# Conv 2's fifth knot turned into a unit-weight product, and its bias moved into the attention

**Trace summary.** How to read it: one execution, slowest core, us unless ns; L and a number is a source line. 1 busy time by engine, 2 the same in 40 slices (tenths; PEclk the granted TensorE clock), 3 DMA queues, 4 the chain that set the end, 5 groups by cost and what they waited for, 6 DMA issues and landing times.

```text
span 1746.8 us, 33764 instructions
## 1 busy us (share of the span) xinstructions
PE 1471.2 (84%) x7834; PEld 1002.3 (57%) x7834; DVE 1395.1 (80%) x2704; ACT 731.8 (42%) x1840; POOL 1225.4 (70%) x1207
## 2 busy tenths in 40 slices
PE   3978888888888879999999999997777777777673
PEld 2856666666666656777777777774444333333332
DVE  6259999999999957988888888885776666666664
ACT  3533333333333353333333333335554555555553
POOL 5027777777777757777777777743677777777776
PEclk8989999999999979999999999997998999998998
DMA  8994444444445435878787777863333233323330
GB/s 136 160 121 107 105 106 110 105 107 107 110 104 108 98 91 155 213 215 216 213 212 209 208 209 211 208 177 82 78 70 70 69 70 70 72 71 66 73 72 18
DMA packets 451934, 218.45 MB, mean 125 GB/s; under 512 B 306089, under 2 KB 432058, under 8 KB 451896
## 3 DMA queue, kind: packets, MB, share of 16 engines
q1 hardware_dynamic: 355584, 138.37, 31.1%
q0 software_dynamic: 44864, 65.52, 17.6%
q10 hardware_dynamic: 51448, 14.14, 6.4%
HBM read 128.08 MB, written 92.64 MB: 126 GB/s over the span
## 4 chain that ended last, share of the span: by engine, by line
PE 34%; POOL 9%; issue 8%; ACT 5%; DVE 4%; DMA 4%; POOLq 0%; DVEq 0%; ACTq 0%; SPq 0%
PE bank L1016 17%; POOL gath L610 5%; POOL out_dram L617 4%; PE bank L1009 3%; PE bank L1146 3%; DMA gath<-M,gidx 2%; PE bank L1077 2%; PE bank L1060 2%; PE bank L1165 1%; DVE arena L1636 1%; PE bank L1049 1%; PE bank L1038 1%; PE bank L1069 1%; DVE arena L1624 1%; ACT arena L915 1%
## 5 line engine op out<-in xcount | busy, mean ns | idle before, releaser
L1016 PE MATMUL bank<-Wk,arena 128*128 128x320 f32 (+1 forms) x2352 | 652.8, 460 | 56.9 <-ACT arena L786 56.9
L610 POOL DMA_INDIRECT gath<-T,gidx x392 | 397.6, 1014 | 121.5 <-issue 117.6
L1016 PEld LDWEIGHTS bank<-Wk,arena 128*128 128x128 f32 (+1 forms) x2352 | 328.2, 189 | 262.0 <-issue 145.5
L786 ACT ACTIVATE arena<-bank 128x256 f32<-128x256 f32 (+1 forms) x392 | 169.7, 433 | 349.7 <-PE bank L1009 349.6
L610 POOL DMA_INDIRECT gath<-in_x_dram,gidx x196 | 194.7, 993 | 141.8 <-ACT gidx L706 83.3
L610 POOL DMA_INDIRECT gath<-M,gidx x196 | 211.1, 1077 | 108.6 <-issue 54.5
L617 POOL DMA_INDIRECT T<-srow,sidx x196 | 206.7, 1055 | 69.6 <-issue 59.4
L617 POOL DMA_INDIRECT out_dram<-srow,sidx x196 | 199.7, 1019 | 61.4 <-issue 60.8
L1425 DVE TENSOR_TENSOR arena<-bank,A 128x320 f32<-128x320 f32 x392 | 190.9, 487 | 57.7 <-PE bank L1016 53.6
L1009 PE MATMUL bank<-ident,arena 128*128 128x128 f32 x980 | 171.7, 274 | 12.4 <-DVE arena L1405 12.4
L1009 PEld LDWEIGHTS bank<-ident,arena 128*128 128x128 f32 x980 | 124.1, 141 | 43.4 <-issue 12.6
(11 more groups left out here) (212 smaller groups left out, 2685.9 us busy)
## 6 DMA issues: line engine op xcount, KB each, us to landing
T<-arena SPq DMA_DIRECT2D x96, 272.0 KB, 3.9
arena<-T SPq DMA_DIRECT2D x48, 544.0 KB, 5.5
T<-zero ACTq DMA_DIRECT2D x1, 13281.2 KB, 100.9
B<-arena SPq DMA_DIRECT2D x49, 256.0 KB, 3.3
arena<-B SPq DMA_DIRECT2D x49, 256.0 KB, 3.7
arena<-in_x_dram SPq DMA_DIRECT2D x48, 256.0 KB, 4.0
out_dram<-arena SPq DMA_DIRECT2D x48, 256.0 KB
begins_cut<-begins_d SPq DMA_DIRECT2D x49, 128.5 KB, 3.4
```

Source lines behind the costliest of these rows:

```text
L610: pool.indirect_dma_start(out=gath[slot][:, j, k, 0:width], out_offset=None, in_=table, in_offset=bass.IndirectOffsetOnAxis(gidx[slot][:, ...
L786: act.activation(ZT[j // 2][:, first:first + chunks, :], bank[j % 2][:, 0:chunks * P], ACT.Relu)\
L1016: return pe.matmul(bank[2 + r][:, 0:KO], ZT[q][rows, chunk, :], Wk[n - 1][rows, weights].rearrange("p k o -> p (k o)"), start=start, stop= ...
```

**Timings so far.**

| | before |
|---|---|
| time, median of 3 runs | 1747.36 us (1746.79 to 1749.2) |
| the profiled execution: its time, its span | 1748.64 us, 1746.8 us |
| mean granted TensorE clock | 0.955 |
| busy share PE, DVE, ACT, POOL | 84%, 80%, 42%, 70% |
| conv 2 (900 to 1000 us): PE, DVE, ACT, POOL busy of 100 us | 100.00, 88.50, 35.20, 77.15 |
| granted TensorE clock there | 1.00 |
| DMA there | 213 GB/s, mean share of the engines 0.81 |

**Reference program.**

```python
def spline_conv(x, edge_index, pseudo, W, root, bias):
    xk = jnp.einsum('ni,kio->nko', x, W)            # W: (25, 64, 64)
    v = pseudo * (K - 1); bot = jnp.floor(v); frac = v - bot
    for s0 in (0, 1):
        for s1 in (0, 1):
            b0 = frac[:, 0] if s0 else 1.0 - frac[:, 0]
            b1 = frac[:, 1] if s1 else 1.0 - frac[:, 1]
            idx = clip(bot[:, 0] + s0, 0, K - 1) + K * clip(bot[:, 1] + s1, 0, K - 1)
            msg = msg + (b0 * b1)[:, None] * xk[src, idx]
    agg = segment_max(msg, dst); agg = where(isfinite(agg), agg, 0)
    return agg + x @ root + bias

h = relu(layernorm(x))
c1 = relu(spline_conv(h, ..., W1, root1, bias1))
x = x + spline_conv(c1, ..., W2, root2, bias2)      # conv 2
h = relu(layernorm(x))
logits = (h @ A1)[dst] - (h @ A2)[src] + d          # d: a small MLP of edge_attr_3
a = segment_softmax(logits, dst)
x = x + segment_sum(a * ((h @ A3)[src] + d), dst)
```

**Modification.** Since the hat weights sum to 1, the sum over five knots of w_k (x W_k) equals the sum over four knots of w_k (x (W_k - W_last)) plus x W_last. In conv 2 VectorE now spreads over four knots, and the fifth product takes the ends' turned source rows (`ehT`), whose turn and evacuation move one step ahead; the rows are laid out by end first, so that two source tiles lie in one turned block. The weights are made once, ahead of conv 2. Bias 2 is no longer added in `base_out`; the attention adds it when it evacuates the turned rows (`XR`) and to the values (`weigh_values`), whose weights sum to 1.

```diff
@@ -543,7 +545,7 @@
                 if (g + 1).within(G):
                     load_ends(t, g + 1)
                 if g.within(G):
-                    wait(sp, t["base"], g, "out")
+                    wait(sp, t["base"], g)
                     sp.sem_inc(sp_gate, 1)
                     sp.dma_start(B2[bass.ds(g.from_end(G, EG), EG)].rearrange("(t p) c -> p t c", p=P),
                                  be[g.parity]).then_inc(t["bstore"][g.parity], 16)
...
@@ -601,6 +603,8 @@
                 pool.dma_start(Wqk[0:C, q, :], a["L1_gnn_W1"]).then_inc(s_w, 16)
                 pool.dma_start(Wqk[C:P, q, :], a["L1_gnn_W2"]).then_inc(s_w, 16)
                 pool.dma_start(Wv[C:P, q, :], a["L1_gnn_W3"]).then_inc(s_w, 16)
+                pool.dma_start(bias2_col[C * q:C * q + C, :], a["L0_gnn_bias2"].rearrange("(c a) -> c a", a=1))\
+                    .then_inc(s_w, 16)
             third_bound = pool.to_reg(3 * N - 1)
             out_bound = pool.to_reg(N - 1)
...
@@ -650,7 +654,7 @@
                 n = g + 3
                 if n.within(G):
                     wait(pool, t["gidx"], n, "dst")
-                    wait(pool, t["base"], n - SLOTS, "acc")
+                    wait(pool, t["base"], n - SLOTS)
                     wait(pool, t["idx"], n - SLOTS)
                     pool.sem_inc(pool_gate, 1)
                     gather(n.slot(SLOTS), T1n, 0, ROW, t["gathered"])
...
@@ -782,7 +786,7 @@
                         wait(act, s["turn"], g, f"t{j}")
-                        first, chunks = (0, 2) if j % 2 == 0 else (2, 3)
+                        first, chunks = (0, 2) if j % 2 == 0 else (2, 3 if n == 1 else 2)
                         act.activation(ZT[j // 2][:, first:first + chunks, :], bank[j % 2][:, 0:chunks * P], ACT.Relu)\
                             .then_inc(s["zt"].sem, 1)
...
@@ -798,9 +802,6 @@
                         act.activation(srow[e.slot(SLOTS)][:, :, C], back_tiles_of(rowI, e), ACT.Copy)\
                             .then_inc(s["rowid"].sem, 1)
                     if n == 2 and g.within(G):
-                        wait(act, s["et"], g)
-                        wait(act, s["er"], g - 1)
-                        act.activation(ehT[:, :], bank[6][:, :], ACT.Relu).then_inc(s["ets"].sem, 1)
                         wait_fill(act, s["nload"], g, 16)
                         wait(act, s["npe"], g - 1, "nt")
                         act.activation(nh[:, :, :], nt[g.parity][:, :, 0:C], ACT.Copy).then_inc(s["xn"].sem, 1)
...
@@ -840,6 +841,11 @@
                         act.activation(jst[:, 4, :], jst[:, 2, :], ACT.Sqrt).then_inc(s["root"].sem, 1)
                     if (g + 1).within(G):
                         evacuate(g + 1, 0)
+                        if n == 2:
+                            wait(act, s["et"], g + 1)
+                            wait(act, s["er"], g)
+                            wait(act, s["prod"], g, "m3")
+                            act.activation(ehT[:, :], bank[6][:, :], ACT.Relu).then_inc(s["ets"].sem, 1)
                         evacuate(g + 1, 1)
                 each(act, step, 3, 2, ahead=3)
...
@@ -890,7 +896,7 @@
                     e = g + 1
                     wait(act, at["xt"], e)
                     wait(act, at["ce"], e - 1)
-                    act.activation(XR[:, :], bank[0][:, :], ACT.Copy).then_inc(at["xr"].sem, 1)
+                    act.activation(XR[:, :], bank[0][:, :], ACT.Identity, bias=bias2_col[:, :]).then_inc(at["xr"].sem, 1)
                 if (g + 3).within(G, SLOTS):
                     copy_gidx(g + 3)
                 if g.within(G):
...
@@ -1012,23 +1018,33 @@
                 def product_pair(g, q, between=None):
-                    def part(r, chunk, weights, rows, start, stop):
-                        return pe.matmul(bank[2 + r][:, 0:KO], ZT[q][rows, chunk, :],
+                    def part(r, stationary, weights, rows, start, stop):
+                        return pe.matmul(bank[2 + r][:, 0:KO], stationary[rows],
                                          Wk[n - 1][rows, weights].rearrange("p k o -> p (k o)"), start=start, stop=stop)
                     whole, low, high = slice(0, P), slice(0, C), slice(C, P)
+                    if n == 1:
+                        knots_0, shared, knots_1 = (0, 1), ZT[q][:, 2, :], (3, 4)
+                    else:
+                        knots_0, shared, knots_1 = (0, 1), ehT[:, q * P:q * P + P], (2, 3)
                     wait(pe, s["zt"], g, f"zt{2 * q}")
                     wait(pe, s["comb"], g - 1 if q == 0 else g, "v2" if q == 0 else "v0")
-                    part(0, 0, 0, whole, True, False)
-                    part(0, 1, 1, whole, False, False)
-                    wait(pe, s["zt"], g, f"zt{2 * q + 1}")
+                    for k in (0, 1):
+                        part(0, ZT[q][:, knots_0[k], :], k, whole, k == 0, False)
+                    if n == 1:
+                        wait(pe, s["zt"], g, f"zt{2 * q + 1}")
+                    else:
+                        wait(pe, s["ets"], g)
                     wait(pe, s["comb"], g - 1 if q == 0 else g, "v3" if q == 0 else "v1")
-                    part(0, 2, 2, low, False, True).then_inc(s["prod"].sem, 1)
-                    part(1, 2, 2, high, True, False)
+                    part(0, shared, 2, low, False, True).then_inc(s["prod"].sem, 1)
+                    part(1, shared, 2, high, True, False)
                     if between:
                         between()
-                    part(1, 3, 0, whole, False, False)
-                    part(1, 4, 1, whole, False, True).then_inc(s["prod"].sem, 1)
+                    if n == 2:
+                        wait(pe, s["zt"], g, f"zt{2 * q + 1}")
+                    for k in (0, 1):
+                        mm = part(1, ZT[q][:, knots_1[k], :], k, whole, False, k == 1)
+                    mm.then_inc(s["prod"].sem, 1)
                 def turn_messages(e):
                     wait(pe, s["comb"], e, "msg")
...
@@ -1055,7 +1071,7 @@
                     if n == 1:
                         wait(pe, s["out"], g - 1, "out")
                     else:
-                        wait(pe, s["base"], g, "acc")
+                        wait(pe, s["base"], g)
                     for q in range(4):
                         mm = pe.matmul(bank[7][:, q * P:q * P + P], nhT[:, q * P:q * P + P], root[n - 1][:, :],
                                        start=True, stop=True)
...
@@ -1094,8 +1110,6 @@
                     if g.within(G):
                         product_pair(g, 0, back)
-                        if n == 2:
-                            turn_ends(g)
                         turn_z(g, 2)
                     else:
                         back()
...
@@ -1111,6 +1125,8 @@
                     if g.within(G):
                         product_pair(g, 1)
                     if (g + 1).within(G):
+                        if n == 2:
+                            turn_ends(g + 1)
                         turn_z(g + 1, 1)
                     if g.within(G):
                         node_roots(g)
...
@@ -1125,6 +1141,7 @@
             for name in ("comb", "row", "out"):
                 end_of(pe, cs[1][name])
             end_of(pe, m2["norm"], LAST_PASS[0][1])
+            pe.wait_ge(s_unit, 1)
             conv(2)
             last_pass(*LAST_PASS[1])
             for name in ("comb", "row", "out"):
...
@@ -1382,13 +1399,14 @@
                     wait_fill(dve, s["gathered"], g, 32 * TPG)
                     wait(dve, s["et"], g - 2)
                     wait(dve, s["z"], g - 2, "z3")
-                    rows = gath[g.slot(SLOTS)].rearrange("p t e c -> p (t e) c")
-                    V_.tensor_tensor((lnc, lnq)[g.parity][:, :, :], rows[:, :, 0:C], rows[:, :, U:U + C], ALU.add)\
+                    rows = gath[g.slot(SLOTS)].rearrange("p t e c -> p e t c")
+                    V_.tensor_tensor((lnc, lnq)[g.parity].rearrange("p (e t) c -> p e t c", e=2),
+                                     rows[:, :, :, 0:C], rows[:, :, :, U:U + C], ALU.add)\
                         .then_inc(s["h"].sem, 1)
                 def spread_z(g, j):
-                    knots_of = slice(0, K) if j % 2 == 0 else slice(K - 1, KR)
+                    knots_of = slice(0, K - 1) if n == 2 else slice(0, K) if j % 2 == 0 else slice(K - 1, KR)
                     if n == 1:
                         wait(dve, s["a0r"], g)
                         w = a0r[:, j, knots_of]
...
@@ -1400,11 +1418,12 @@
                         i = g.parity * TPG + j
                         row = lnc[:, i:i + 1, :]
                     else:
-                        row = (lnc, lnq)[g.parity][:, 2 * j:2 * j + 1, :]
-                    at_ = j % 2 * KO
-                    V_.tensor_tensor(Z[g.parity][:, j // 2, at_:at_ + KO].rearrange("p (k c) -> p k c", c=C),
-                                     row.broadcast_to([P, K, C]),
```

(29 more changed lines are left out.)

**Effect.** The kernel needs nearly the same time, 0.38% less.

| | before | changed |
|---|---|---|
| time, median of 6 runs | 1747.65 us (1744.55 to 1749.2) | 1740.71 us (1738.94 to 1742.74) |
| ratio, 95% interval | | 0.9962 (0.9951 to 0.9972) |
| span of the profiled execution | 1746.8 us | 1739.8 us |

A forecast was written before the change was run, and what follows sets the result against it. Conv 2 was taken as bound by TensorE (10.61 us a group) and GpSimd's gathers (10.60); 0.22 us less over 49 groups makes 10.8 us, some 9 to 10 remaining: 1738.2 us, 8 in 10 between 1734.0 and 1745.0.

The forecast's parts named there:

- The main cause: TensorE in conv 2: four chunks turned instead of five per product pair, 0.22 us a group less, 10.8 us over 49 groups.
- The step that failed: GpSimd's gathers in conv 2, 10.60 us a group, shed about 0.2 us through the bias addition's removal and shorter spreads.
- the surplus that the forecast gave to the bias addition: Conv 2 gathers beyond 10.0 us a group: stretched where VectorE works SBUF to SBUF; one overlapping the bias addition took 1.15 us.
- the sum: TensorE's saving in conv 2, 0.22 us a group, 10.8 us over 49 groups; some 9 to 10 us remain.
- The small terms: Weight subtraction ahead of conv 2, hidden while first gathers land; bias within two attention instructions, priced at nothing.
- The extra order of work: On TensorE in conv 2: the ends' turn and its ReLU move a step ahead, hidden by two products and node roots.
- The rival: Conv 2 gathers' surplus has another cause, GpSimd keeps 10.6 us a group, TensorE waits, 1747 us; within 0.2% had chance 0.14.

**Why the prediction held, and which of its steps did not.**

The forecast was 1738.2 us, between 1734.0 and 1745.0; the kernel took 1740.71 us (before 1747.65). The forecast gain was sized a third too high: some 9 to 10 us, where the medians differ by 6.9.

**The main cause, as forecast.** The fifth knot's chunks are no longer turned: two 128-column turns of 0.11 us less for each group of 512 edges. A group of conv 2 took 10.39 us in the chain of waits instead of 10.61, and TensorE was 100.00 us busy of 100 before and after. It was TensorE that set this pace: with the knots' part of the change alone (four chunks turned, bias 2 still added in conv 2) the groups took 10.39 us as well and the kernel 0.9975 of before (0.9957 to 0.9993), and with the bias' part alone (bias 2 moved, five chunks turned) they took 10.67 us and the kernel 1.0012 of before (1.0002 to 1.0021).

**The step that failed: that the gathers had no time to give, and that the bias addition had to go for them to follow.** The forecast took two engines that both never pause, TensorE at 10.61 us a group and GpSimd at 10.60, for two equal limits. It let the gathers follow only because the bias addition's removal, and besides it the shorter spreads over the knots, would give them 0.2 us a group. With that addition alone taken out, the gathers did get faster, 10.40 us a group, but their last one then ended 12.4 us before its rows were used and nothing was gained. With the addition kept and the chunks gone, the gathers followed to 10.39 us a group all the same. VectorE's spreads were shorter in that kernel too, so it refutes the need for the addition's removal and leaves open what the spreads gave.

In each kernel in which TensorE led, but the one with the bias alone moved, the gathers' mean period came out within 0.02 us of TensorE's. The reason that fits is that a gather is stretched by what VectorE does at the gather's start, so that how much the gathers stretch depends on how the two lists stand to each other. Three traces show the first half of this from 660 to 1150 us: those of the kernel before, of the changed one and of the one with the addition kept and the chunks gone. Of 735 gathers that started while VectorE was at no operation from SBUF to SBUF, one took 1.05 us or more. Of 307 that started under such an operation with over 0.25 us of it still to come, 242 did, up to 1.45 us, and in most cases ended 0.8 us after it. So the surplus that the forecast gave to the bias addition hangs on the moment and not on the instruction: of the gathers from 850 to 1050 us that overlapped that addition by 0.3 us or more, all 18 took 1.05 us or more in the kernel before, and none of 16 took over 1.0 us in the kernel that kept the addition. That the stretch settles where the periods agree was read from the traces and not isolated. The Trainium skill says in its page "GPSIMD Engine Reference" (section 8, Key points) that GpSimd shares its SBUF interfaces with VectorE and contends with its instructions of two SBUF inputs; the traces agree, with the limit that such an instruction that began later in a gather left it under 1.0 us in 311 of 321 cases.

**How near the other limit was.** With half of the node root products left out, 0.44 us less for TensorE, a group took 10.21 us and not the 9.95 of TensorE's own work (10.39 less 0.44), and VectorE waited for gathered rows in every group, 1.1 to 1.8 us from the tenth on. So this change used 0.22 us of the roughly 0.4 us (10.61 less 10.21) that the gathers allow in conv 2, measured with the bias addition gone and the spreads over four knots. In the changed kernel TensorE leads by little: its last gather ended 1.9 us before the first use of its rows, and with half of the node root products left out, where VectorE does wait, it was 1.6 to 2.3 us from the tenth group on.

**What the sum left out: the two ends of conv 2.** 0.22 us times 49 groups supposes that all groups run at TensorE's pace. Over the first ten groups the gathers lead in both kernels (VectorE waits for the gathers' DMA in front of eight of them before, of all ten after), and these took 104.6 us before and 105.6 after: nothing gained. At the other end, the load of the last group's 106 partitions of node rows is used by ScalarE some 14 us after its issue (1155.40 to 1169.64), where full loads of 128 partitions land in 5.5. TensorE waits longer for it in the changed kernel, 2.51 us instead of 1.73: it is through with its work ahead 12.5 us after the issue and not 12.9, and the load itself took 14.2 us and not 13.9. Behind the shorter pause the granted clock had stayed at 1.00; behind the longer one it stood at 0.50 (1.2 GHz) for 2.9 us, and twelve product records took 4.66 us instead of 3.25. The length of the pause does not decide this alone: with the knots' part of the change alone TensorE paused 2.57 us at the same place, the clock stayed at 1.00 and the twelve took 3.26 us. The stretch from the last group's first use of its rows to the attention's first gather grew from 33.03 to 34.82 us. With the load issued in two parts it took 30.64 us in the changed kernel, which then ran in 1734.96 us, some 4 us less when each is measured against the kernel before beside it (0.9938 where it was 0.9962), and 31.10 us in the kernel before, which gained 0.7 us in the medians (0.9979 to 1.0002 of itself unsplit). Between these two the change is worth some 9.3 us (6 to 13): that is near what the forecast had summed, and too wide to tell it from the 6.9 us measured without the split.

The Trainium skill says in "DMA: Bandwidth & Descriptors" (section "Why a DMA increments its semaphore by 16 and not by 1") that a transfer runs on the largest number of engines, up to 16, that divides the outermost dimension of both its sides; by this rule an estimate is 2 engines for 106 partitions and 16 for 96. The late landing and its cure agree with that: from 1158.5 to 1162 us, with the load of 106 partitions under way, the mean busy share of the 16 engines was 0.14 at 43 GB/s, where two of sixteen make 0.125, and from 1158 to 1160 us it was 0.79 with the split and 0.14 without.

**The small terms.** The subtraction of weights took 0.82 us at 652.72, and VectorE then still waited 3.07 us for the first gathered rows: hidden, as forecast. The bias in the attention made ScalarE's evacuation 687 ns instead of 597 and VectorE's product 757 instead of 691; the attention took 550.0 us against 550.3, and over all profiles 548.2 to 550.2 us in the four with the bias there and 546.1 to 551.3 in the three without it. So no price shows, within a spread of some 5 us that hides one of that size. The extra order of work, the ends' turn a step ahead, cost no pause of TensorE in steady groups.

**The rival.** That the gathers would hold their 10.6 us a group, and the time stay at 1747 us, did not happen in any kernel with four chunks a tile pair: 10.38 to 10.39 us a group in three of them, 10.21 in the one with half of the node root products left out.

Open: with the knots' part alone the ten runs fall into two heaps, 1735 to 1737.5 and 1740.6 to 1746 us. One profile, of the fast heap, has a conv 2 like the changed kernel's and an attention 4 us shorter. Whether the bias' part costs or saves the whole kernel a microsecond or two is therefore not settled: alone it was 0.1% slower, and the kernel without it stands at 0.9975 of before (0.9957 to 0.9993) beside 0.9962 (0.9951 to 0.9972) with it.

**What to carry to other kernels.**

Two engines that are both always busy need not both be limits: one of them may be stretched by the other's work and follow it. Take the suspected load off one at a time; if the time between a producer's end and the first use of what it made then grows (2.6 us, then 12.4), the producer was not the limit. When a pipeline's period shrinks, look at what has a fixed latency at its ends, above all odd-sized last transfers: there is less work left to hide it behind, and a pause may cost the clock too, as it did in one of the two profiles with a pause of 2.5 us.

**What the runs showed of the hardware.**

- A load of 106 partitions was used some 14 us after its issue, where one of 128 partitions landed in 5.5 us; in parts of 96 and 10 it kept nobody waiting. In 3.5 us of its way the 16 DMA engines were 0.14 busy on the mean, at 43 GB/s.
- A pause of 1.73 us in front of TensorE's last group left the granted clock at 1.00; one of 2.51 us was followed by 2.9 us at 0.50, and one of 2.57 us, in a kernel with the same work ahead of it, by 1.00 throughout.
- An indirect gather took GpSimd mostly 0.95 us, and up to 1.45 us when it started while VectorE worked from SBUF to SBUF; of 735 that started with VectorE at no such work, one took 1.05 us or more. The same VectorE addition stretched every gather that it overlapped by 0.3 us or more in one kernel and none in another. Where TensorE led, the gathers' period came out equal to TensorE's, 10.62 us beside 10.64 before and 10.38 us beside 10.38 after, without GpSimd waiting for anything that the profile shows.
- ScalarE's 128x512 evacuation took 687 ns with a bias column added and 597 ns as a plain copy.
